# Adding the expert results onto stored residual rows with one scatter at a time, in a graph network and mixture-of-experts kernel

## The edit

The output is written in two steps. In layer 2 each block of residual rows is stored to `out` when complete; the stores of the last two blocks stand ahead of the loads of the expert weights on the same queue (SyncE's), each behind its wait for `x2_made`. GpSimd waits for all seven stores before its first scatter. In the expert stage each block of results is scattered onto the rows of `out` with an adding DMA; rows of padding have an index beyond N - 1 and are left out by the bounds check. Since both experts of a row add to the same place, GpSimd waits for the landing of each scatter before the next. The buffer `y_d`, its loads, the additions and the stores at the end are gone, and so is the column of `rows_d` that told the first expert from the second.

```diff
@@ -58,8 +58,7 @@
     RB = TILES + 1
     BTURNS = BLOCKS // UB
     BTURNS_MIN = -(-2 * N // (P * UB))
-    RW = D + 2
-    GT = 5
+    RW = D + 1
     assert H == 512 and D == 256 and E == 8 and TAIL > 0 and CTAIL > 0 and CFULL == CHUNKS - 1
     assert TILES == QG * SG and BLKS * BW - TILES == BW - 1 and SLAST == P and MC <= 512
     assert CB == 4 and CLAST == 32 and ITEMS < IPAD and IGROUPS % 2 == 0 and IPAD <= 1024
@@ -83,7 +82,6 @@
         a_d = nc.dram_tensor("a_d", [STRIPS, P, TILES, SW], F32).ap()
         g_d = nc.dram_tensor("g_d", [TILES, P, 2 * H], F32).ap()
         rows_d = nc.dram_tensor("rows_d", [(E * RB + 1) * P, RW], F32).ap()
-        y_d = nc.dram_tensor("y_d", [2 * NP + BLOCKS * P, D], F32).ap()
 
 
         w2b = sb("w2b", [P, KH, D])
@@ -116,7 +114,7 @@
         block_pos = sb("block_pos", [P, 2, BLOCKS])
         block_pos_i = sb("block_pos_i", [P, BLOCKS], I32)
         block_expert_i = sb("block_expert_i", [P, BLOCKS], I32)
-        dest = sb("dest", [P, 3, BLOCKS])
+        dest = sb("dest", [P, BLOCKS])
         dest_i = sb("dest_i", [P, UB], I32)
 
 
@@ -226,8 +224,6 @@
         hbT = [at(o + u * KH * P * 4, f"hbT{u}", [P, KH, P]) for u in range(UB)]
         o += UB * KH * P * 4
         assert o <= RING
-        ys = at(RING, "ys", [P, 2, TILES, D])
-        assert RING + 2 * TILES * D * 4 <= Z3 + 20544
 
         psum = ctx.enter_context(nc.psum_tensor("psum", [P, 8 * 512], F32))
         bank = [psum[:, i * 512:(i + 1) * 512] for i in range(8)]
@@ -259,11 +255,9 @@
         bx_turned, bx_out, w_copied, bh, bg_out, by, by_out, dest_made = (
             S("bx_turned"), S("bx_out"), S("w_copied"), S("bh"), S("bg_out"), S("by"), S("by_out"), S("dest_made"))
         block_put = [S(f"block_put{u}") for u in range(UB)]
-        ys_in = [S(f"ys_in{g}") for g in range(len(range(0, FULL, GT)) + 1)]
-        first_added, summed, out_put = S("first_added"), S("summed"), S("out_put")
+        out_put = S("out_put")
         dve, act_s, pool_s = S("dve"), S("act_s"), S("pool_s")
 
-        parts_out = [(t0, min(t0 + GT, FULL), P) for t0 in range(0, FULL, GT)] + [(FULL, TILES, TAIL)]
         CP = [P] * (CB - 1) + [CLAST]
 
         def tiles_of(b):
@@ -355,10 +349,21 @@
                 sp.dma_start(a_d[s, :, :, 0:w], strip[:, s % 2, :, 0:w].bitcast(F32)).then_inc(strip_put[s], 16)
             for s in range(STRIPS - 2, STRIPS):
                 sp.wait_ge(strip_put[s], 16)
+            def put_residual(b):
+
+                sp.wait_ge(x2_made, b + 1)
+                t0, n = b * BW, len(tiles_of(b))
+                if n == BW:
+                    sp.dma_start(out[t0 * P:(t0 + n) * P, :].rearrange("(t p) d -> p t d", p=P), xs[:, t0:t0 + n, :]).then_inc(out_put, 16)
+                else:
+                    sp.dma_start(out[t0 * P:N, :], xs[0:TAIL, t0, :]).then_inc(out_put, 16)
+
             for L in range(2):
                 for b in range(BLKS):
                     for q in range(QG):
                         load_group(L, b, q)
+                        if L == 1 and 1 <= b < BLKS - 1 and q == QG - 1:
+                            put_residual(b - 1)
                         if (L, b, q) == (1, 0, 2):
                             sp.wait_ge(ring_used, group_of(1, 0, 0))
                             for j in range(2):
@@ -373,6 +378,8 @@
                             sp.dma_start(xs[0:TAIL, FULL, :], x[FULL * P:N, :]).then_inc(xs_in, 16)
 
             sp.wait_ge(ring_used, 2 * BLKS * QG)
+            for b in range(BLKS - 2, BLKS):
+                put_residual(b)
             sp.dma_start(we1[:, :, :, :].rearrange("p e k n -> p (e k) n"),
                          W1.rearrange("e (k p) n -> p (e k) n", p=P)).then_inc(expert1_in, 16)
             sp.dma_start(we2[:, :, :, :].rearrange("p e k n -> p (e k) n"),
@@ -438,8 +432,7 @@
             pool.iota(region[:, :], [[RB * P, E]], base=0, channel_multiplier=0, **f32).then_inc(consts, 1)
             pool.memset(fill[:, 0:D], 0.0).then_inc(consts, 1)
             pool.iota(fill[:, D:D + 1], [[1, 1]], base=NP, channel_multiplier=1, **f32).then_inc(consts, 1)
-            pool.memset(fill[:, D + 1:D + 2], -1.0).then_inc(consts, 1)
-            pool.wait_ge(consts, 16)
+            pool.wait_ge(consts, 15)
             pool.affine_select(out=ident[:, :], in_=ident[:, :], compare_op=ALU.not_equal, fill=1.0,
                                base=0, pattern=[[-1, P]], channel_multiplier=1).then_inc(consts, 1)
             pool.affine_select(out=before[:, :], in_=ones[:, :], compare_op=ALU.is_gt, fill=0.0,
@@ -479,12 +472,17 @@
                         pool.indirect_dma_start(rows_d[:, :], bass.IndirectOffsetOnAxis(slot_i[0:r, c, t:t + 1], 0),
                                                 rows[0:r, k, j, :], None).then_inc(scattered[k], 16)
             middle = middle_turns(pool)
+            pool.wait_ge(out_put, 16 * BLKS)
             with pool.Fori(0, middle + 2) as n:
                 for u in range(UB):
                     pool.wait_ge(by_out, n * UB + (u + 1))
                     pool.nop(nofuse=True)
-                    pool.indirect_dma_start(y_d[:, :], bass.IndirectOffsetOnAxis(dest_i[:, u:u + 1], 0),
-                                            yb[:, u, :], None).then_inc(block_put[u], 16)
+
+
+                    pool.indirect_dma_start(out[:, :], bass.IndirectOffsetOnAxis(dest_i[:, u:u + 1], 0), yb[:, u, :], None,
+                                            bounds_check=N - 1, oob_is_err=False,
+                                            compute_op=ALU.add).then_inc(block_put[u], 16)
+                    pool.wait_ge(block_put[u], n * 16 + 16)
 
         @block.scalar
         def _(act):
@@ -1039,7 +1037,6 @@
                     ins = v.max_index(top_i[:, t, :], top[:, t, :], gates[:, t, :])
                 then(ins)
                 then(v.tensor_copy(top[:, ts, :], top_i[:, ts, :]))
-                v.tensor_copy(rows[:, b % 2, 0:n, D + 1:D + 2], top[:, ts, 0:1])
                 for k, pick in enumerate((first, second)):
                     ins = v.tensor_tensor(pick[:, ts, :], expert_id[:, 0:n, :], top[:, ts, k:k + 1].to_broadcast([P, n, E]),
                                           ALU.is_equal)
@@ -1128,11 +1125,7 @@
             def prepare(m, c):
                 i, u = m * UB + c, c % UB
                 v.wait_ge(block_in[u], m * 16 + (c // UB + 1) * 16)
-                node, expert = xb[:, u, D:D + 1], xb[:, u, D + 1:D + 2]
-                v.tensor_scalar(dest[:, 0, ds(i, 1)], expert, block_expert[:, ds(i, 1)], float(NP), ALU.not_equal, ALU.mult)
-                v.scalar_tensor_tensor(out=dest[:, 1, ds(i, 1)], in0=expert, scalar=0.0, in1=block_row[:, ds(i, 1)],
-                                       op0=ALU.is_lt, op1=ALU.mult)
-                v.tensor_copy(dest[:, 2, ds(i, 1)], node).then_inc(dest_made, 1)
+                v.tensor_copy(dest[:, ds(i, 1)], xb[:, u, D:D + 1]).then_inc(dest_made, 1)
                 e = v.value_load(block_expert_i[0:1, ds(i, 1)], min_val=0, max_val=E - 1)
                 if c >= UB:
                     v.wait_ge(bh, m * UB + (c + 1 - UB))
@@ -1144,8 +1137,7 @@
                 v.wait_ge(dest_made, m * UB + (c + 1))
                 if c >= UB:
                     v.wait_ge(block_put[u], m * 16 + (c // UB) * 16)
-                v.scalar_tensor_tensor(out=dest_i[:, u:u + 1], in0=dest[:, 0, ds(i, 1)], scalar=dest[:, 1, ds(i, 1)],
-                                       in1=dest[:, 2, ds(i, 1)], op0=ALU.add, op1=ALU.add)
+                v.tensor_copy(dest_i[:, u:u + 1], dest[:, ds(i, 1)])
                 v.wait_ge(by, m * UB + (c + 1))
                 v.tensor_tensor(yb[:, u, :], bank[5 + u][:, 0:D], b2_all[:, ds(e, 1), :].rearrange("p e d -> p (e d)"),
                                 ALU.add).then_inc(by_out, 1)
@@ -1165,12 +1157,6 @@
             for c in range(UB, 2 * UB):
                 take_y(middle, c)
 
-            for g, (t0, t1, n) in enumerate(parts_out):
-                v.wait_ge(ys_in[g], 32)
-                v.tensor_tensor(xs[0:n, t0:t1, :], xs[0:n, t0:t1, :], ys[0:n, 0, t0:t1, :], ALU.add).then_inc(first_added, 1)
-                v.wait_ge(first_added, g + 1)
-                v.tensor_tensor(xs[0:n, t0:t1, :], xs[0:n, t0:t1, :], ys[0:n, 1, t0:t1, :], ALU.add).then_inc(summed, 1)
-
 
 _INS = ['x', 'src', 'dst', 'L0_gnn_W1a', 'L0_gnn_b1a', 'L0_gnn_W1b', 'L0_gnn_b1b', 'L0_gnn_W2a', 'L0_gnn_b2a',
         'L0_gnn_W2b', 'L0_gnn_b2b', 'L0_gnn_eps1', 'L0_gnn_eps2', 'L0_ffn_Wg', 'L0_ffn_bg', 'L0_ffn_W1', 'L0_ffn_b1',
```

More of the change, by code:

```diff
@@ L335, in _ @@
                     sp.dma_start(to, of).then_inc(weights_in, 16)
-            sp.wait_ge(consts, 18)
+            sp.wait_ge(consts, 17)
             sp.dma_start(rows_d[E * RB * P:(E * RB + 1) * P, :], fill[:, :]).then_inc(fill_put, 16)
@@ L404, in _ @@
                     load_block(m, UB + u)
-            for u in range(UB):
-                sp.wait_ge(block_put[u], middle * 16 + 32)
```

(3 more changed lines are left out.)

## What the kernel has to compute

```python
def _gin_agg(h, src, dst, eps, n):
    return (1.0 + eps) * h + segment_sum(h[src], dst, n)

def gnn(x, ...):
    h = _gin_agg(x, src, dst, eps1, n)
    h = relu(relu(h @ W1a + b1a) @ W1b + b1b)
    h = _gin_agg(h, src, dst, eps2, n)
    return relu(h @ W2a + b2a) @ W2b + b2b

def ffn(x, ...):
    _, idx = top_k(x @ Wg + bg, 2)
    mask = one_hot(idx, 8).sum(axis=-2)
    h = gelu(einsum('td,edh->teh', x, W1) + b1)
    y = einsum('teh,ehd->ted', h, W2) + b2
    return einsum('ted,te->td', y, mask)

x = x + gnn(_layernorm(x), ...)
x = x + ffn(_layernorm(x), ...)
```

## Where the time went without the edit

| | |
|---|---|
| median of 3 runs | 1369.12 us (1369.07 to 1369.34) |
| profiled execution | 1369.5 us, span 1367.7 us |
| busy, share of the span: TensorE, VectorE, ScalarE, GpSimd | 84%, 39%, 26%, 11% |
| expert stage, first to last scatter record | 1132.90 to 1329.65 us |
| in 1132 to 1323 us: TensorE busy, granted clock | 191.00 of 191.00 us, 1.00 |
| in 1323 to 1367.7 us: TensorE busy, DMA share | 4.09 of 44.70 us, 0.69 |
| `xb` loads, issue to landing, median | 2.1 us |

### Its profile

One profiled execution on the slowest core, in us unless ns is written; L12 is line 12 of the kernel. 1 busy time (PEld: TensorE's weight loads), 2 busy tenths in 40 slices (PEclk: granted clock), 3 DMA queues, 4 the chain that ended last, 5 costly groups with the idle time before them and its releaser, 6 DMA issues.

```text
span 1367.7 us, 19920 instructions
## 1 busy us (share of the span) xinstructions
PE 1152.6 (84%) x5370; PEld 833.7 (61%) x5371; DVE 533.9 (39%) x2259; ACT 353.4 (26%) x669; POOL 150.7 (11%) x175
## 2 busy tenths in 40 slices
PE   3567666664999999999999999999999729999980
PEld 0222222223756656556577888888888729999970
DVE  7999999981100011010011312222121344444434
ACT  1666666660111111111100000000010004344430
POOL 1010000000000000000003020202112032222220
PEclk9875667676999999999999999999999959999995
DMA  7224233336623333342277242524342372222218
GB/s 207 96 96 192 120 168 144 144 168 228 219 86 115 121 110 115 108 170 81 68 284 272 80 170 90 185 77 147 127 135 70 128 241 69 69 69 71 74 49 280
DMA packets 77294, 186.07 MB, mean 136 GB/s; under 512 B 11934, under 2 KB 50791, under 8 KB 75585
## 3 DMA queue, kind: packets, MB, share of 16 engines
q1 hardware_dynamic: 69842, 166.16, 34.6%
q0 software_dynamic: 6960, 19.31, 4.0%
q10 hardware_dynamic: 447, 0.00, 0.0%
HBM read 120.80 MB, written 64.64 MB: 136 GB/s over the span
## 4 chain that ended last, share of the span: by engine, by line
PE 71%; DVE 13%; issue 6%; DMA 5%; DVEq 2%; SPq 1%; ACT 1%; POOL 1%; POOLq 0%; ACTq 0%
PE psum L683 32%; PE psum L820 7%; PE psum L831 7%; PE psum L702 6%; PE psum L712 5%; DVE pick_m L949 5%; DVE pick_s L948 4%; PE psum L665 3%; PE psum L749 3%; PE psum L694 3%; DMA ring<-a_d 2%; PE psum L686 1%; SPq L411 1%; DVEq L948 1%; PE psum L809 1%
## 5 line engine op out<-in xcount | busy, mean ns | idle before, releaser
L683 PE MATMUL psum<-ring,gp 128*128 128x512 f32 (+1 forms) x1400 | 324.2, 382 | 2.5 <-DVE diag_lo L974 1.9
L683 PEld LDWEIGHTS psum<-ring,gp 128*128 128x128 f32 x1400 | 247.1, 188 | 49.7 <-issue 2.8
L665 PE MATMUL psum<-pick_m,pick_s 128*128 128x400 f16 x616 | 177.4, 450 | 107.3 <-DVE pick_m L949 83.1
L665 PEld LDWEIGHTS psum<-pick_m,pick_s 128*128 128x128 f16 x616 | 74.2, 120 | 209.9 <-issue 193.1
L949 DVE TENSOR_SCALAR pick_m<-col_h,key 128x400 f16<-128x400 f16 x616 | 193.3, 314 | 0.0
L683 PE MATMUL psum<-ring,xp 128*128 128x512 f32 (+1 forms) x700 | 174.6, 398 | 18.4 <-DVE diag_lo L974 18.4
L948 DVE TENSOR_SCALAR pick_s<-col_h,src_low 128x128 f16<-128x128 f16 x616 | 163.1, 265 | 12.3 <-PE psum L665 11.9
L683 PEld LDWEIGHTS psum<-ring,xp 128*128 128x128 f32 x700 | 125.8, 190 | 52.6 <-issue 29.6
L971 DVE SCALAR_TENSOR_TENSOR diag_f<-ident,scale,ring 128x128 f32<-128x128 f32 x50 | 25.3, 505 | 222.4 <-DMA ring<-a_d 221.3
L820 PEld LDWEIGHTS psum<-xbT,w_now 128*128 128x128 f32 x864 | 106.5, 195 | 4.9 <-ACT xbT L602 2.2
L820 PE MATMUL psum<-xbT,w_now 128*128 128x128 f32 x864 | 107.2, 278 | 1.5 <-DVE w_now L1139 1.0
(11 more groups left out here) (175 smaller groups left out, 849.2 us busy)
## 6 DMA issues: line engine op xcount, KB each, us to landing
ring<-a_d SPq DMA_DIRECT2D x60, 1280.0 KB, 5.7
a_d<-strip SPq DMA_DIRECT2D x12, 3200.0 KB, 9.1
we<-in_L_ffn_W_dram SPq DMA_DIRECT2D x2, 4096.0 KB, 21.0
xb<-rows_d SPq DMA_DIRECT2D x54, 129.0 KB, 2.1
g_d<-g_st POOLq DMA_DIRECT2D x11, 512.0 KB, 3.1
ys<-y_d SPq DMA_DIRECT2D x8, 640.0 KB, 9.0
ring<-a_d SPq DMA_DIRECT2D x10, 320.0 KB, 3.2
xp_f<-in_x_dram SPq DMA_DIRECT2D x1, 3072.0 KB
```

Of the source, the lines that this page charges most:

```text
L665: pe.matmul(psum[:, ds(off, MC)], pick_s[:, h, k, :], pick_m[:, h, k, :], start=False, stop=False, skip_group_check=True).then_inc(items_d ...
L683: mm = pe.matmul(to[:, 0:w], of, moving, start=(s == 0 and k == 0), stop=last and not mine)
```

## On the chip

Slower: a run takes 2.5% more time than it did.

The kernel takes 1403.99 us (median of 4 runs, 1403.68 to 1408.04) where it took 1369.18: a ratio of 1.0251, 95% interval 1.0238 to 1.0265. It is slower by 34.8 us.

The account below looks back on a forecast made before the run. The prediction took TensorE to bound the expert stage before the change and the scatter chain after it. It summed 1369 - 28 + 4 + 46 = 1391 us and predicted 1392 us, from 1347 to 1450.

Parts of the forecast that it names:

- the link: Expert stage: chained scatters, not TensorE, set the pace at 4.6 us a block, losing 46 us over 53 intervals.
- plain link: Expert stage: landing 2.5 us plus 0.8 to 1.9 us wake-up and issue, 3.3 to 4.4 us without adding.
- the surcharge: Expert-stage scatters: adding costs 0.5 to 2 us more a block, since each write must first read its row.
- The gain at the end: After the last scatter: loads, two additions and stores go, saving 28 us, from 1332.1 to 1359.9.
- The hand-over: Before the expert stage: the two last residual stores delay the weight loads 5.5 us; 4 us taken as lost.
- The counter-case: Expert stage: adding almost free, wake-up overlaps, link 3.7 us, TensorE sets the pace, about 1346 us; chance of faster 0.28.

## Looking back

### Why the kernel became slower, and where the prediction held

**The main cause.** Each scatter onto the output must wait for the one before it to land, and an adding scatter lands late. Landing (3.8 us, median) and wake-up (about 1 us) make a link of 4.77 us for each of 54 blocks, where TensorE needs 3.73. With the addition taken out of this chain and all else kept (the output then lacks the residual and one expert), the kernel took 1347.2 us instead of 1404.0; the addition in the chain thus costs 57 to 59 us, against a gain of 22 to 24 us from all the rest of the change (the kernel before itself took 1369.2 and 1370.7 us in the two comparisons, hence the spreads). Either half by itself costs next to nothing: adding scatters with several in flight took 1373.8 us (with the filling of their target), plain scatters one at a time 1372.2 us, both beside 1370.7 us for the kernel before in the same comparison. Only together do they pass TensorE's pace.

**The step that decided, the link, held.** The prediction said that scatters in a chain would set the pace at 4.6 us a block and cost 46 us, plain link 3.3 to 4.4 us, addition 0.5 to 2 us more. Measured: a median distance of 4.77 us with adding scatters and 58.5 us more from first to last scatter; with plain ones 3.6 us, where TensorE sets the average of 3.73, so that link is at most that long on average. The estimate was 0.2 us a link too low, which 53 links turn into 12 us. The closeness is in part luck: the middles of the two stated ranges, 3.85 and 1.25 us, add up to 5.1, and nothing in the prediction says why 4.6 was taken.

**Its reason for the surcharge was half of it.** The prediction laid it on the read of the row before its write. Of the 1.1 us that the landing takes longer (3.8 against 2.7), 0.58 us are GpSimd's record (1.56 against 0.98), the work of issuing; the rest, about 0.5 us, comes behind it, in the transfers. It depends on rows being moved: a scatter with only padding, whose rows are all left out, lands after 2.7 us when adding and 2.1 when plain, which is no more than the records differ, though it has three times the packets too. That fits a read of each row ahead of its write, but no run separates the read from the rest of the transfer. The Trainium skill, on its page "DMA: Bandwidth & Descriptors", section "Rules for kernel authors", says that an accumulating DMA reads its destination and writes it later, that another write that lands in between is lost, and that one waits for the earlier DMA's semaphore; that loss was not tried here. The wait in this chain is therefore part of the design, and its price is what to forecast.

**The gain at the end was nearly right.** The prediction took 28 us for the loads, additions and stores that follow the last scatter. Behind the start of the last scatter the profiled executions have 7.6 us instead of 38.05, 30.4 less. The 28 us ended at 1359.9 us, read as the end of the last store; that is when the queue had issued it, and the span ended 7.8 us later, where the changed kernel has 4.9 us behind its last landing.

**The hand-over was priced too low.** The prediction gave 4 us. The first scatter started 10.2 us later in the profiled execution, which was itself 4 us above the median; 1.9 us of the 10.2 had been lost well ahead of the hand-over. In the kernel with plain scatters, the same up to there, it started at 1139.8, 6.9 us later than before. Its loads of the weights began at 1087.1 us, just as the prediction said; the step that failed is what came of it. Putting the last two stores behind these loads gave back 4.0 us of the kernel's time, or 5.5 when each is compared with the kernel before as timed beside it. The prediction watched the last scattered row (landing at 1118.2 us) and supposed that the late loads would hide partly beneath it. The trace shows another path: the small `fill` stores, which fill up the last block of each expert, stand on the same queue behind the load of `b2`, whose issue takes 15 to 17 us, and so they began 9.5 us later, 1113.39 instead of 1103.94 (at 1111.29 in the kernel with plain scatters). The first block waits for them: the last of them lands at 1127.7 us, and no longer does the last scattered row decide.

**The sum.** Forecast 1369 - 28 + 4 + 46 = 1391 us; by the profiled spans it is 1367.7 - 30.4 + 10.2 + 58.5 = 1406.0 us. Direction, mechanism and order of size held; the time lay 12 us above the predicted one by the medians (1404 and 1392), inside the range of 1347 to 1450. The link alone makes these 12 us; the hand-over, 3 us dearer than forecast, and the end, 2 us better, nearly cancel. The counter-case, 1346 us with TensorE setting the pace, is what plain scatters in the same chain measured (1347.2): it hung on the addition being free, and it was not.

**Left open.** With plain scatters one at a time, the last distance is 4.2 to 4.4 us, not 3.6, and in the changed kernel the last two scatters stand 4.30 us apart although the former moved no rows and landed after 2.7 us, with 1.4 us in which the profile shows no wait. Why the last wake-up is longer was not settled.

### What to carry to other kernels

When transfers that overlapped are made to wait for one another, multiply the full link (issue, landing, wake-up of the engine that waits) by their number and hold one link against the pace of the engine that set the stage; below that pace it is nearly free, above it every block pays. A transfer that moves nothing is a link all the same: the last but one scatter, all padding, still held the last one back for 4.3 us from start to start. Price the addition in the transfer as a longer link, not as bandwidth: the MB did not change. And when a store is put ahead of loads on a queue, look at what stands last on that queue, since all of it moves.

In the profile, a chain of waits that names a result as the releaser can mislead when buffers are full: count how many scatters still follow the last result.

### What the runs showed of the hardware

- An adding indirect DMA of up to 128 rows of 1 KB (some 0.12 MB on average) holds GpSimd's record for 1.56 us against 0.96 to 0.98 for a plain one, and lands 3.8 us after its start against 2.7 (medians, both waited for one at a time). It takes 144 packets against 48 for the same bytes, and in one pair of full scatters they run for 1.4 us against 0.5.
- With all rows left out by the bounds check, a scatter keeps its 144 or 48 packets and lands after 2.7 us (adding) or 2.1 (plain), apart by no more than the records.
- The bounds check costs nothing that can be seen: a plain scatter, one at a time, has a record of 0.98 us and a landing of 2.7 with it, 1.03 and 2.8 without (medians; the targets differ).
- Between the landing that GpSimd waits for and its next record lie about 0.9 to 1.2 us. The Trainium skill's page "DMA: Bandwidth & Descriptors", section "Anatomy of one DMA — SWDGE (gpsimd) path", puts the fixed cost of a DMA from GpSimd at about 2.0 us, mostly the confirmation that the last byte has landed. The landings here are of that size, 2.7 us with rows and 2.1 without any, the record of 0.98 included; how much of them is the confirmation no run here shows.
- Without the wait, GpSimd issued the last two adding scatters 2.35 us apart, less than the 3.8 us of one landing.
- The load of `b2` (1 MB, one row of 8 KB to each of 128 partitions) behind the 8 MB of expert weights held SyncE's queue for 15 to 17 us in its issue, in every kernel.
